# Six products without a reader on TensorE around the last item's projection, centring and variance

### Which function is being tuned?

```python
def _layer(x, wqkv, qs, ksc, wo, lg, lb, w1, b1, w2, b2):
    ...
    x = x + o @ wo
    h = shift_token(x)
    mu = h.mean(-1, keepdims=True)
    var = h.var(-1, keepdims=True)
    h = (h - mu) / jnp.sqrt(var + 1e-05) * lg + lb
    h = h @ w1 + b1
    a, g = jnp.split(h, 2, axis=-1)
    h = a * jax.nn.gelu(g, approximate=False)
    x = x + h @ w2 + b2
    return x
```

### What was edited?

Four calls of `keep_busy` in slot 7 of TensorE's program: one product before `project`, one before `norm_center`, one before `norm_var` and three behind it. Each is 128 x 128 by 128 x 256, fp32, of the constant `mean_w`, into `sc[0]`; it waits for no semaphore and raises none.

```diff
@@ -2387,6 +2387,8 @@
                 if has(b + 2):
                     query_key(b + 2, 0, 1)
+                if b == ITEMS - 1:
+                    keep_busy(sc[0], 1)
                 if has(b):
                     project(b)
@@ -2403,8 +2407,12 @@
                 if has(b + 1):
                     turn_probs(b + 1, 0, 1)
+                if b == ITEMS - 1:
+                    keep_busy(sc[0], 1)
                 if has(b):
                     norm_var(b)
+                if b == ITEMS - 1:
+                    keep_busy(sc[0], 3)
                 if has(b + 2):
                     value_rows(b + 2, 0)
```

### Where does the old version spend its time?

How to read it: one execution, slowest core, us unless ns; L and a number is a source line. 1 busy time by engine, 2 the same in 40 slices (tenths; PEclk the granted TensorE clock), 3 DMA queues, 4 the chain that set the end, 5 groups by cost and what they waited for, 6 DMA issues and landing times.

```text
span 344.9 us, 8712 instructions; the slowest of 8 cores (340.6 to 344.9 us)
## 1 busy us (share of the span) xinstructions
PE 324.1 (94%) x3253; PEld 227.0 (66%) x3253; DVE 276.9 (80%) x497; ACT 259.3 (75%) x520; POOL 202.4 (59%) x242
## 2 busy tenths in 40 slices
PE   8899899999899999999789999999999999998875
PEld 6676455544565445555568787887878878786754
DVE  1688886887988999899889899798997988975612
ACT  2767775979765558647697998989989898897633
POOL 4009796689999899975567545375453752430000
PEclk9899999999989999999999999999999999999986
DMA  6927000000000000000000000000000000000000
GB/s 127 224 86 241 4 3 2 2 0 2 2 2 0 2 4 2 2 0 0 2 3 2 2 2 0 3 3 0 2 3 2 1 3 3 17 0 18 2 15 15
DMA packets 10648, 6.91 MB, mean 20 GB/s; under 512 B 4865, under 2 KB 9583, under 8 KB 10607
## 3 DMA queue, kind: packets, MB, share of 16 engines
q1 hardware_dynamic: 10007, 6.10, 6.8%
q0 software_dynamic: 304, 0.13, 0.4%
q10 hardware_dynamic: 296, 0.13, 0.1%
HBM read 5.96 MB, written 0.52 MB: 19 GB/s over the span
## 4 chain that ended last, share of the span: by engine, by line
PE 34%; ACT 8%; issue 8%; POOL 2%; DVE 0%; POOLq 0%; ACTq 0%
PE bank L1949 10%; PE dbu L1989 7%; PE bank L2107 4%; PE bank L2088 3%; PE bank L2154 3%; ACT pr L958 3%; PE dbu L2032 2%; PE dbu L2049 2%; PE dbu L2013 1%; PE bank L2115 1%; ACT kT L926 1%; ACT vs L948 1%; PE bank L2116 1%; ACT sqk L909 1%; ACT a_rstd L979 1%
## 5 line engine op out<-in xcount | busy, mean ns | idle before, releaser
L551 POOL TENSOR_TENSOR hst<-hst,cs 128x1024 f32<-128x1024 f32 x30 | 70.5, 2358 | 11.8 <-ACT cs L745 5.5
L1942 PE MATMUL bank<-hst,ident 128*128 128x512 f32 x128 | 60.8, 602 | 0.3 <-POOL hst L551 0.3
L736 ACT ACTIVATE dA<-delta,a_neg 128x510 f32<-128x510 f32 x64 | 42.1, 710 | 13.0 <-DVE hst L1294 7.6
L958 ACT ACTIVATE pr<-dbu,nb,rn 128x128 f32<-128x128 f32 x128 | 48.3, 465 | 4.0 <-DVE nb L1425 3.1
L1949 PE MATMUL bank<-wqkv,hT 128*128 128x512 f32 x144 | 48.0, 443 | 0.9 <-DVE rot_b L1398 0.9
L1305 DVE TENSOR_TENSOR_SCAN hst<-dA,dbu 128x1024 f32<-128x1024 f32 x16 | 36.6, 2286 | 11.1 <-PE dbu L1915 9.6
L590 POOL TENSOR_TENSOR rot_a<-rot_a,rot_b 128x512 f32<-128x512 f32 x32 | 40.9, 1280 | 7.6 <-DVE rot_b L1398 6.6
L1942 PEld LDWEIGHTS bank<-hst,ident 128*128 128x128 f32 x128 | 23.8, 190 | 22.6 <-issue 20.4
L1294 DVE TENSOR_TENSOR_SCAN hst<-dA,dbu 128x512 f32<-128x512 f32 x32 | 37.4, 1208 | 1.1 <-PE bank L1942 0.6
L1949 PEld LDWEIGHTS bank<-wqkv,hT 128*128 128x128 f32 x144 | 25.2, 189 | 7.6 <-DVE rot_b L1398 2.2
L623 POOL TENSOR_TENSOR hf<-a_hf,hf 128x256 fp32r<-128x256 f32 x8 | 5.8, 731 | 38.6 <-DVE a_hf L1462 38.6
(11 more groups left out here) (215 smaller groups left out, 726.8 us busy)
## 6 DMA issues: line engine op xcount, KB each, us to landing
wqkv_whole<-in_wqkv SPq DMA_DIRECT2D x2, 768.0 KB, 7.8
w_whole<-in_w SPq DMA_DIRECT2D x2, 341.0 KB
w_conv<-in_conv_w SPq DMA_DIRECT2D x1, 512.0 KB, 8.6
wo<-in_wo SPq DMA_DIRECT2D x1, 512.0 KB
out<-so SPq DMA_DIRECT2D x4, 128.0 KB, 1.9
xin<-in_x SPq DMA_DIRECT2D x2, 128.0 KB, 3.4
w_in<-in_W_in SPq DMA_DIRECT2D x1, 256.0 KB, 6.4
wmod<-in_wmod SPq DMA_DIRECT2D x1, 256.0 KB, 4.2
```

Of the source, the lines that this page charges most:

```text
L551: pool.tensor_tensor(tile, tile, seqs(cs[weighed_before(g) % 2][:, :]).unsqueeze(2).broadcast_to([128, 2, HALVES, SEQ]), ALU.mult).then_in ...
L736: last = act.activation(dA[r][:, :, k, 1:], seqs(delta[pair][:, k, :])[:, :, 1:], ACT.Exp, scale=a_neg[:, k, n:n + 1])
L958: last = act.activation(pr[hp][:, k, :], sc[hp][:, k * 128:(k + 1) * 128], ACT.Exp, scale=rn[e % 2][t][:, h:h + 1], bias=nb[hp][:, k:k + 1])
L1942: last = pe.matmul(seqs(yp[k][:, :]), ident[:, :], hst[n % RING][:, :, k, :], start=(n == 0), stop=(n == STATE - 1))
```

### How fast was the old version?

| | us |
|---|---|
| time, median of 3 runs (345.97 to 348.81) | 346.4 |
| span of the profiled execution, slowest core (6) | 344.9 |
| spans of cores 0 to 7 | 343.7, 343.8, 342.7, 343.2, 340.6, 342.5, 344.9, 344.8 |
| TensorE busy, core 6 | 324.1 (94%) |
| last item: TensorE idle before projection, centring, variance, gated products | 0.8, 0.3, 0.5, 1.5 |
| last item: `ge` on ScalarE, `mid` on VectorE, for one block | 0.47, 0.48 |
| last item: low half of `hf` on GpSimd (333.67 to 334.40) | 0.73 |
| last output row: `xf`, `fo`, two turns, `so` from 340.65 to | 342.56 |

### What was predicted before the run?

Bound: the last item's unoverlapped chain, projection to products down. Restored clock saves 1.9 us, less 0.2 us delay at the centring: 1.7 us net, taken as 1.4 because of cores 0 and 1. Predicted 345.0 us, range 343.9 to 346.6.

### What happened to the run time?

Run time stayed within half a per cent, down by 0.44%.

| | before | after |
|---|---|---|
| time, median of 15 executions each, us | 345.86 | 344.76 |
| ratio to before (95% interval) | | 0.9956 (0.9941 to 0.9971) |
| span of the profiled execution, slowest core, us | 344.9 (core 6) | 342.8 (core 4) |
| spans of cores 0 to 7, us | 343.7, 343.8, 342.7, 343.2, 340.6, 342.5, 344.9, 344.8 | 341.6, 339.1, 341.8, 342.0, 342.8, 339.1, 341.5, 338.9 |
| from the last low half of `hf` to the last `xf`, by core, us | 5.97 to 7.07 | 5.40 to 5.42 |

The ratio is worth 0.0044 x 345.9 = 1.5 us, with an interval from 1.0 to 2.0; the medians differ by 1.1. In some executions the cores of one die show a lower clock throughout and take longer, and ratios and mean spans leave those executions out. The last line of the table is called the tail here: from the start of GpSimd's last `hf` (L623) to the start of VectorE's last `xf` (L1479).

The account below looks back on a forecast made before the run.

Parts of the forecast that it names:

- the last product down: End of the last item's chain: the last product down was put at 0.5 us at full clock.
- The clock falls because TensorE waits, and holds if the waits are filled: Last item: TensorE idles 1.5 us before its gated products, clock halves near 333.4 us, returns near 340; fillers can restore it.
- one chance in three: Last item's gated products: clock falls again as TensorE waits for GpSimd and banks, leaving some 0.4 us; about one in three.
- the path from the low half to the last product down: Last item, low half's arrival to last product down: 4.3 us at full clock instead of 6.17, saving 1.9 us.
- The four gated products: Start of the binding path in the last item: four gated products take 0.6 us at full clock.
- the hand-overs: Last item's path from the low half to the last product down: hand-overs take 0.35 us of the 4.3 us.
- The single product ahead of the centring: Last item, before the centring: a filler of about 0.49 us in a gap of 0.3 delays the chain by 0.2 us.
- Net gain on the slowest core: Whole kernel: 1.7 us net on the slowest core, taken as 1.4 us since other cores could then set the time.
- cores 0 and 1: Cores only 1.1 us below the slowest; one that gained less would set the time, so 1.4 us was taken.
- 345.0 us, within 1%: Whole kernel's time: 345.0 us predicted, range 343.9 to 346.6; chance of a change within 1% 0.95.
- The strongest way to the slower side: Last item: clock falls as before, fillers delay 0.2 us at centring, up to 0.3 at gated products: 346.9 us.

### Why was the prediction right, and where its terms were off?

**The main cause.** Before the change TensorE's granted clock fell from 2.4 to 1.2 GHz in the last item, on 16 of 16 cores in two profiles. On ten cores this came between 0.9 us ahead of the first gated product and 0.1 us behind its start, on the other six 1.5 to 2.3 us behind it. The six fillers (products that nobody reads) keep TensorE busy in its waits ahead of the gated products. With them the clock stays up on all eight cores until the last product down. The tail, which is the stretch from the start of GpSimd's last `hf` to the start of the last `xf`, shrinks from 5.97 to 7.07 us to 5.40 to 5.42 us. The steps between the start of the projection and the tail keep their length, 6.6 us on every core. The time went from 345.86 to 344.76 us by the medians, and to 0.9956 (0.9941 to 0.9971) of the kernel before by the comparison: 1.5 us.

The mean span of all cores fell by more than the mean tail: 1.6 us against 1.1 (from 6.6 and 6.4 in the two profiles before to 5.4). The rest lies ahead of the projection, where the program is the same; whether it is scatter stays open.

**Is it the filled waits?** The kernels form a row. Each was run beside the kernel before; one has the three fillers behind the variance alone, one the three single ones alone, one nine, one all six at a width of 8 columns instead of 256. Waits are those of TensorE before the projection, the centring, the variance and the gated products of the last item, with their sum; spans are the mean over all cores of the executions that the comparisons use. The profiles show the clock along the time for eight cores each; of the other executions there is the mean granted clock of each core. In the profiles no core whose clock held in the tail has a mean below 0.990, and 24 of the 26 whose clock fell have 0.988 or less, so cores at 0.988 or less are counted too.

| fillers | waits, us | cores whose clock fell, in profiles | cores at 0.988 or less, in the executions compared | tail, us | ratio | mean span, us |
|---|---|---|---|---|---|---|
| none | 0.8 + 0.3 + 0.5 + 1.5 = 3.1 | 16 of 16 | 210 of 240 | 5.97 to 7.07 | 1 | 342.9 |
| six, 8 columns | 0.7 + 0.2 + 0.4 + 0.9 = 2.2 | 8 of 16 | 51 of 104 | 5.40 to 7.02 | 0.9993 (0.9973 to 1.0014) | 342.4 |
| three single | 0.3 + 0 + 0 + 1.5 = 1.8 | 2 of 8 | 27 of 80 | 5.40 to 6.23 | 0.9982 (0.9964 to 1.0000) | 341.9 |
| three behind the variance | 0.8 + 0.3 + 0.5 + 0.2 = 1.8 | 0 of 8 | 0 of 40 | 5.41 to 5.43 | 0.9952 (0.9936 to 0.9968) | 341.3 |
| all six | 0.3 + 0 + 0 + 0.2 = 0.5 | 0 of 8 | 1 of 112 | 5.40 to 5.42 | 0.9956 (0.9941 to 0.9971) | 341.3 |
| nine, six of them behind | 0.3 + 0 + 0 + 0 = 0.3 | 0 of 8 | 0 of 48 | 5.40 to 5.42 | 0.9951 (0.9926 to 0.9976) | 341.5 |

The less idle TensorE was in the whole stretch, the rarer the fall. That the products are merely there isn't enough: at 8 columns half of the cores still fall, and the slowest core's time shows no gain (0.9993), though the mean span is 0.5 us lower.

The two rows with 1.8 us show that the place counts beside the sum. With the longest wait filled none of 40 cores is at 0.988 or less; with it left at 1.5 us and the short ones filled, 27 of 80 are, in 9 of 10 executions. Their times differ too: the intervals of the ratios meet only at 0.9964 to 0.9968. Why the place counts no run here shows.

The Trainium skill, "TensorE: Matmul & The Clock Gate", section "What's actually happening", says that the clock is gated by how busy TensorE has been lately, and that the look at it runs freely and does not start with the kernel. This agrees with the runs: one program falls on some cores and not on others (2 of 8, 8 of 16). Before the change the fall came anywhere from 0.9 us ahead of the first gated product to 2.3 us behind it, and the clock stayed down longer on some cores than on others (tails 5.97 to 6.26 us, and 6.64 to 7.07). Its section "HAM oscillation — how this bites in real kernels" ties the loss to a single long idle wait. Here the longest wait ahead of the fall was 1.5 us, and filling only the short ones around it already spared six cores of eight. The measurement decides: in this kernel short waits counted too.

**Step by step.**

- *The clock falls because TensorE waits, and holds if the waits are filled.* Right. The forecast gave one chance in three that it falls again during the gated products; with three or more fillers behind the variance this came up on none of 24 cores in profiles. The forecast also had the clock fall ahead of the gated products and come back when the products are done. Both were read from one core. On six of 16 cores before the change it fell only during the gated products, and on core 3 it was back at 336.2 us, 2.7 us ahead of the last `xf` (338.92).
- *At full clock the path from the low half to the last product down is 4.3 us instead of 6.17, 1.9 us saved.* Right in kind, too large by 0.3: it measured 4.61 us (333.92 to 338.53), so 1.56 us are saved. The four gated products take 0.79 us until ScalarE starts, not 0.6, and the last product down 0.70, not 0.5; the hand-overs, at 0.22 instead of 0.35, give 0.13 of this back. Both terms had been taken by the rate inside a long row of products: eight matmuls in a row take 1.97 us, 0.25 each, but the two of a product on its own take 0.70.
- *The single product ahead of the centring delays the chain by 0.2 us.* Wrong: no delay. The wait of 0.3 us that the profile shows begins at a modelled end of the products before. The filler starts 0.22 us after the turns of the output do, and the centring starts 0.69 us after them (328.33 to 329.02), as before (328.86 to 329.54: 0.68).
- *Net gain on the slowest core 1.7 us, taken down to 1.4 because cores 0 and 1 lie only 1.1 us below.* The errors nearly cancel, which is luck. The saving was 0.3 us too large, the delay of 0.2 us did not exist, and the 0.3 us taken off for cores 0 and 1 had no ground: they held nothing back, since every core had the fall to lose (their tails went from 6.64 to 5.42 and from 6.26 to 5.40). Net, the slowest cores' tails differ by 6.98 - 5.42 = 1.56 us.
- *345.0 us, within 1%.* Measured 344.76. The kernel before, too, came out 0.5 us lower over 15 executions (345.86) than over the three that the prediction had (346.4), so part of the nearness is luck. The ratio is the surer check: 1.5 us (1.0 to 2.0), where 1.4 was forecast.
- *The strongest way to the slower side (the clock falls all the same, and fillers only delay).* It did not happen, and its price was too high: nine fillers delayed nothing either (344.56 to 345.0 us in every kernel that has the three behind the variance, tails 5.40 to 5.43).

### What carries over to other kernels?

Look at the granted clock in the last stretch of a kernel, where no other work covers TensorE's waits: a half-rate stretch under a serial chain costs real time (0.6 to 1.65 us here), and products without a reader in the waits ahead of it give it back. Put them where the longest wait is: three there were enough here, and three in the short waits around it were not. Check the clock on every core, since one kernel can show the fall on 2 cores and not on 6. What a filler costs is counted to the moment when the next operand that binds arrives, not to the first wait behind it.

### What did the runs show of the hardware?

A product of 8 columns is not nearly free: three products, which are six matmuls, take 0.73 us at 8 columns and 1.46 us at 256.

The eight cores run the same program and end up to 4 us apart, and most of it is the same clock earlier on. Cores 1 and 4 of the kernel after, spans and clock, and then the windows 12 to 14 and 102 to 104 us of TensorE, of core 1 and of core 4:

```profile
core 1: 339.1 us, clock 1.000
...
core 4: 342.8 us, clock 0.990
```

```profile
12.00:14.00 2.00, 2.00 (x11) 1.00 0.91 274
102.00:104.00 2.00, 2.00 (x6) 1.00 0.00 0
```

```profile
12.00:14.00 2.00, 2.00 (x6) 0.52 0.85 283
102.00:104.00 2.00, 2.00 (x55) 0.50 0.00 0
```

Core 4 lost its clock twice. Just ahead of the first fall TensorE was busy for 0.80 of 2 us:

```profile
10.00:12.00 2.00, 0.80 (x3) 1.00 1.07 210
```

But core 1, which lost its clock never, shows the same there:

```profile
10.00:12.00 2.00, 0.80 (x4) 1.00 0.92 205
```

So this idle stretch alone does not decide it, as in the last item, where one program falls on some cores only. Core 4 ended 3.7 us behind core 1. In this profile the ends follow the clock: the three cores at 1.000 end at 338.9 to 339.1 us, the four at 0.993 or 0.994 at 341.5 to 342.0, and the one at 0.990 at 342.8. With the tails now equal to 0.02 us, such early falls are what the slowest core has more of than the others. No run here filled the waits ahead of them, so what it would bring is open.
